# Expert weights fetched tile by tile, column-tiled expert products, a reordered start, and gathers, additions and stores batch by batch at the end

### Which function is being tuned?

```python
xn = layernorm(x)
# attention: q, k, v = lowrank(xn; U, V, b) per head
scores = einsum('bqhd,bkhd->bhqk', q, k) / DH ** 0.5
attn_out = einsum('bhqk,bkhd->bqhd', softmax(scores), v)
# mixture of experts
xf = (layernorm(xn) * ln_w + ln_b).reshape(-1, 128)
logits = xf @ router_w                         # (4096, 8)
top_idx, top_score = argmax(logits), sigmoid(max(logits))
for e in range(8):
    xe = xf * where(top_idx == e, top_score, 0)
    routed += (silu(xe @ gate_w[e]) * (xe @ up_w[e])) @ down_w[e]   # I = 256
shared = silu(xf @ sh_gate) * (xf @ sh_up) @ sh_down
out = x + attn_out + xn + routed + shared
```

### What does the change do?

An expert tile's weights are no longer all in SBUF: SyncE reads the tile's expert and fetches gate, up and down weights for two tiles ahead. The rows get the layer norm's scale and shift and their score on GpSimd (three operations a tile) ahead of the transposition. Gate and up are computed with the weights as the stationary operand, so that the hidden rows come out transposed already, and two transposes and a copy per tile go. All products of a tile are split in four column tiles of 32 (`mm4`). Tiles stand 8.6 steps apart in place of 9.1, with one stage less. At the end gathers go batch by batch, two steps apart, each batch is added and stored as soon as it is there. At the start the block mask is applied by VectorE to one factor alone, the second normalization moves from GpSimd to ScalarE, the zero fill waits until the first stacks have landed, and TensorE gets matmuls without a use (`keep_busy`) before the weights and after the projections. The routing moves from step -14 to step 3.

```diff
-    ROW = D + 2
+    ROW = D + 1
...
-    ROUTE = LOGITS + 1
-    RANK = place(ROUTE + 8, "rank", 0) + 1
-    TILE0, TILE_STEP = 86, 9.1
-    for k in range(NS + 2):
+    ROUTE = 3
+    RANK = place(ROUTE + 7, "rank", 0) + 1
+    TILE0, TILE_STEP = 86, 8.6
+    for k in range(NS + 1):
...
-    GATHER = AT["tile", NS + 1] + 4
-    GATHER_AT = {GATHER + 3 * t // 2: (t + NT - TB) % NT for t in range(NT)}
-    ADD = max(GATHER_AT) + 4
-    assert ADD < NGAP and AT["down", NCH - 1] < ADD
-    OUTS_BEFORE_ADD = len([j for j in range(NHALF_G) if AT["out", j] + 2 <= ADD])
+    WEIGHTS = RANK + 20
+    GATHER = AT["tile", NS] + 4
+    GATHER_AT = {GATHER + 2 * t: t for t in range(NT)}
+    ADD_AT = {GATHER + 2 * TB * (b + 1) + 3: b for b in range(B)}
...
+            sp.wait_ge(group_in[0], 16 * N_GROUP)
...
+            experts = {}
+
+            def load_gate_up(k):
+                experts[k] = sp.value_load(TEI[0:1, k:k + 1], min_val=0, max_val=E - 1)
+                for i, w in enumerate((gate_w, up_w)):
+                    sp.dma_start(WGU[:, k % 2, i * I:(i + 1) * I],
+                                 w[ds(experts[k], 1), :, :].rearrange("e d i -> d (e i)")).then_inc(wgu_in[k % 2], 16)
+
+            def load_down(k):
+                sp.dma_start(WD[:, k % 2, :, :],
+                             down_w[ds(experts.pop(k), 1), :, :].rearrange("e (c p) d -> p (e c) d", p=P)).then_inc(wd_in[k % 2], 16)
...
-                    if k == 0:
-                        sp.dma_start(WGU[:, :, 0:I], gate_w.rearrange("e d i -> d e i")).then_inc(w3_in, 16)
-                        sp.dma_start(WGU[:, :, I:2 * I], up_w.rearrange("e d i -> d e i")).then_inc(w3_in, 16)
-                        for c in range(IC):
-                            sp.dma_start(WD[:, :, c, :],
-                                         down_w[:, c * P:(c + 1) * P, :].rearrange("e p d -> p e d")).then_inc(w3_in, 16)
                 if kind == "gu" and k + 2 < NS:
-                    sp.wait_ge(misc_read, IX["gu", k] + 1)
+                    sp.wait_ge(xe_done, k + 1)
                     load_rows(k + 2)
-                if kind == "tile" and k >= 2:
+                    sp.wait_ge(misc_ps, IX["gu", k] + 1)
+                    load_gate_up(k + 2)
+                if kind == "tile" and k >= 1:
                     sp.wait_ge(misc_read, IX["tile", k] + 1)
-                    sp.dma_start(slot_y[(k - 2) * P:(k - 1) * P, :], YS[:, k % 2, :]).then_inc(ys_out[k % 2], 16)
-                if n == AT["tile", 0] - 3:
+                    sp.dma_start(slot_y[(k - 1) * P:k * P, :], YS[:, k % 2, :]).then_inc(ys_out[k % 2], 16)
+                    if k + 1 < NS:
+                        load_down(k + 1)
+                if n == WEIGHTS:
+                    sp.wait_ge(tile_expert, 1)
+                    for k in range(2):
+                        load_gate_up(k)
+                        load_down(k)
+                if n == AT["tile", 0] - 8:
...
-                sp.wait_ge(routed_add, b + 2)
+                sp.wait_ge(routed_add, b + 1)
                 sp.dma_start(out_t[:, b * TB:(b + 1) * TB, :], RES[:, b * TB:(b + 1) * TB, :]).then_inc(out_stored, 16)
+            sp.wait_ge(routed_add, B)
...
-            def normalize_twice(c):
-                normalize(c, 1, lambda j: ZALL[:, c * TC + j, 0:D]).then_inc(z_done, 1)
...
+            def scale_rows(k):
+
+                pool.wait_ge(xs_in[k % 2], (k // 2 + 1) * 16)
+                if k >= 2:
+                    pool.wait_ge(misc_ps, IX["tile", k - 2] + 1)
+                rows, score = XS[:, k % 2, 0:D], XS[:, k % 2, D:D + 1]
+                o.done(nc.gpsimd.tensor_tensor(XE[:, k % 2, :], rows, LNR[:, 0, :], ALU.mult))
+                o.done(nc.gpsimd.tensor_tensor(XE[:, k % 2, :], XE[:, k % 2, :], LNR[:, 1, :], ALU.add))
+                nc.gpsimd.tensor_scalar(XE[:, k % 2, :], XE[:, k % 2, :], score, None, ALU.mult).then_inc(xe_done, 1)
...
-                    pool.wait_ge(routed_add, 1)
+                    pool.wait_ge(routed_add, B)
...
+                if n == AT["tile", 0] - 3:
+                    pool.wait_ge(w_in, 16 * N_W)
+                    scale_rows(0)
+                if kind == "gu" and k + 1 < NS:
+                    scale_rows(k + 1)
...
-                            pool.wait_ge(ys_out[s], 16 * ((NS + 1 - s) // 2))
+                            pool.wait_ge(ys_out[s], 16 * ((NS + s) // 2))
                         pool.wait_ge(scat_out, 16 * NT)
                     pool.indirect_dma_start(out=ZALL[:, t, 0:D], out_offset=None, in_=slot_y[:, :],
-                                            in_offset=bass.IndirectOffsetOnAxis(ap=DSTI[:, t:t + 1], axis=0)).then_inc(yg_in, 16)
-                if n == ADD:
-                    pool.wait_ge(yg_in, 16 * NT)
-                    pool.wait_ge(misc_read, IX["down", NCH - 1] + 1)
-                    pool.wait_ge(o_done, OUTS_BEFORE_ADD)
-                    for b in (B - 1, *range(B - 1)):
-                        t = slice(b * TB, (b + 1) * TB)
-                        nc.gpsimd.tensor_tensor(RES[:, t, :], RES[:, t, :], ZALL[:, t, 0:D], ALU.add).then_inc(routed_add, 1)
+                                            in_offset=bass.IndirectOffsetOnAxis(ap=DSTI[:, t:t + 1], axis=0)).then_inc(yg_in[t // TB], 16)
+                if n in ADD_AT:
+                    b = ADD_AT[n]
+                    t = slice(b * TB, (b + 1) * TB)
+                    pool.wait_ge(yg_in[b], 16 * TB)
+                    pool.wait_ge(misc_read, IX["down", 2 * b + 1] + 1)
+                    pool.wait_ge(o_done, min(4 * (b + 1), OUTS_BEFORE_ADD))
+                    nc.gpsimd.tensor_tensor(RES[:, t, :], RES[:, t, :], ZALL[:, t, 0:D], ALU.add).then_inc(routed_add, 1)
...
+            def normalize_twice(c):
+                act.wait_ge(z_ready, c + 1)
+                for j in range(TC):
+                    last = nc.scalar.activation(ZALL[:, c * TC + j, 0:D], RES[:, c * TC + j, :], ACT.Identity,
+                                                bias=NEG[:, c, j:j + 1], scale=RSTD[:, c, 1, j:j + 1])
+                last.then_inc(z_done, 1)
...
+            normalize_twice(0)
             act.wait_ge(pre_out, 16 * 4)
             for piece in range(1, N_GROUP, 2):
                 load_piece(act, 0, piece)
+            for c in range(1, NCH):
+                normalize_twice(c)
...
                 if kind == "tile":
                     if k < NS:
-                        last = nc.scalar.activation(XET[:, :], PS[:, 7, 3 * P:], ACT.Identity, bias=LNC[:, 1:2],
-                                                    scale=LNC[:, 0:1])
-                    if 1 <= k <= NS:
-                        last = nc.scalar.activation(HRT[:, :], PS[:, 7, P:3 * P], ACT.Copy)
-                    if k >= 2:
-                        if k >= 4:
-                            act.wait_ge(ys_out[k % 2], (k // 2 - 1) * 16)
+                        last = nc.scalar.activation(XET[:, :], PS[:, 7, D:D + P], ACT.Copy)
+                    if k >= 1:
+                        if k >= 3:
+                            act.wait_ge(ys_out[k % 2], (k - 1) // 2 * 16)
                         last = nc.scalar.activation(YS[:, k % 2, :], PS[:, 7, 0:D], ACT.Copy)
                     last.then_inc(misc_read, 1)
                 if kind == "gu":
-                    nc.scalar.activation(THR[:, :], PS[:, 7, 0:I], ACT.Tanh, scale=XS[:, k % 2, D:D + 1]).then_inc(tile_th, 1)
+                    nc.scalar.activation(THR[:, :], PS[:, 7, 0:I], ACT.Tanh, scale=0.5).then_inc(tile_th, 1)
                 if kind == "nm":
...
+            dve.wait_ge(consts, 4)
+            dve.wait_ge(f_in, 16 * N_F)
+            for g in range(G):
+                last = nc.vector.tensor_tensor(FACBD[:, :, g, :, :], FAC[:, :, 0, g, :].unsqueeze(2).to_broadcast([P, 3, HG, DH]),
+                                               BLK[:, :].unsqueeze(1).unsqueeze(3).to_broadcast([P, 3, HG, DH]), ALU.mult)
+            last.then_inc(fac_bd, 1)
             normalize(0)
+            dve.wait_ge(wqkv_ps, 1)
+            nc.vector.tensor_tensor(WQKV[:, :, :].rearrange("p k (h d) -> p k h d", h=H),
+                                    PS[:, 7, 0:3 * DH].rearrange("p (k d) -> p k d", k=3).unsqueeze(2).to_broadcast([P, 3, H, DH]),
+                                    HEAD[:, :].unsqueeze(1).unsqueeze(3).to_broadcast([P, 3, H, DH]),
+                                    ALU.mult).then_inc(wqkv_ready, 1)
             moments(1)
-            dve.wait_ge(wqkv_ps, 1)
-            for g in range(G):
-                half = slice(g * HG * DH, (g + 1) * HG * DH)
-                last = nc.vector.tensor_copy(WQKV[half, :, half],
-                                             PS[half, 7, 0:3 * HG * DH].rearrange("p (k d) -> p k d", k=3))
-            last.then_inc(wqkv_ready, 1)
             normalize(1)
-            moments(2)
...
+            def take_logits():
+                dve.wait_ge(lg_ps, 1)
```

(119 more changed lines are left out.)

50 lines of the change are left out of this document (20 added, 30 removed).

### Where does the old version spend its time?

How to read it: one execution, slowest core, us unless ns; L and a number is a source line. 1 busy time by engine, 2 the same in 40 slices (tenths; PEclk the granted TensorE clock), 3 DMA queues, 4 the chain that set the end, 5 groups by cost and what they waited for, 6 DMA issues and landing times. The chain is left out here.

```text
span 640.3 us, 18871 instructions
## 1 busy us (share of the span) xinstructions
PE 557.4 (87%) x8111; PEld 265.4 (41%) x8111; DVE 426.2 (67%) x806; ACT 370.4 (58%) x533; POOL 213.4 (33%) x278
## 2 busy tenths in 40 slices
PE   3369889899999999999999999999999999999960
PEld 1135334444544454444444544444444444444420
DVE  4846798487876667777776657867677777776100
ACT  1312056655676766766667667665666656664750
POOL 6994646856031410300402403000000000105775
PEclk9779899899999999999999999999999999999995
DMA  6592242144200020222210201222200000001114
GB/s 145 145 291 51 82 119 67 52 130 119 64 23 15 15 64 17 66 72 76 73 39 14 65 14 50 73 73 64 64 19 14 15 15 19 9 7 35 52 51 135
DMA packets 44534, 40.25 MB, mean 63 GB/s; under 512 B 7267, under 2 KB 36515, under 8 KB 44451
## 3 DMA queue, kind: packets, MB, share of 16 engines
q1 hardware_dynamic: 39427, 33.85, 18.6%
q0 software_dynamic: 2048, 4.23, 2.2%
q10 hardware_dynamic: 2976, 0.96, 0.8%
HBM read 23.08 MB, written 15.67 MB: 61 GB/s over the span
## 5 line engine op out<-in xcount | busy, mean ns | idle before, releaser
L681 DVE TENSOR_REDUCE MXP<-PS 128x1 f32<-128x512 f32 x512 | 338.3, 687 | 156.6 <-PE PS L839 154.1
L554 ACT ACTIVATE U<-PS 128x1024 f32<-128x1024 f32 x256 | 256.9, 1026 | 103.7 <-PE PS L839 103.4
L839 PE MATMUL PS<-KS,QS 96*32 96x512 bf16 x2240 | 216.3, 390 | 27.0 <-DMA KS<-split_scr 15.8
L839 PE MATMUL PS<-QS,KS 99*32 99x512 bf16 x2048 | 156.7, 379 | 1.4 <-ACT U L554 1.0
L998 PE MATMUL PS<-U,VST 128*32 128x256 f32 x2048 | 155.2, 381 | 0.6 <-ACT U L554 0.6
L839 PEld LDWEIGHTS PS<-KS,QS 96*32 96x32 bf16 x2240 | 57.7, 95 | 149.7 <-DVE MXP L681 96.9
L998 PEld LDWEIGHTS PS<-U,VST 128*32 128x32 f32 x2048 | 64.2, 111 | 44.4 <-issue 6.3
L428 POOL TENSOR_TENSOR RES<-RES,U 128x256 f32<-128x256 f32 x16 | 11.6, 727 | 199.0 <-DVE U L816 199.0
L839 PEld LDWEIGHTS PS<-QS,KS 99*32 99x32 bf16 x2048 | 57.0, 97 | 44.6 <-issue 6.5
L401 POOL CAST NMP<-NMF 128x16 bf16<-128x16 f32 x48 | 9.8, 205 | 148.9 <-DVE NMF L688 146.8
L958 PE MATMUL PS<-WGU,U 128*128 x78 | 43.8, 644 | 6.3 <-ACT NMT L595 4.1
(11 more groups left out here) (128 smaller groups left out, 478.9 us busy)
## 6 DMA issues: line engine op xcount, KB each, us to landing
QS<-split_scr SPq DMA_DIRECT2D x48, 128.0 KB, 3.4
split_scr<-PARTS SPq DMA_DIRECT2D x14, 384.0 KB, 3.2
KS<-split_scr SPq DMA_DIRECT2D x42, 128.0 KB, 3.2
U<-slot_x SPq DMA_DIRECT2D x39, 65.0 KB, 1.8
slot_y<-U SPq DMA_DIRECT2D x39, 64.0 KB, 1.5
slot_x<-U SPq DMA_DIRECT2D x1, 2275.0 KB, 14.1
RES<-in_x_dram SPq DMA_DIRECT2D x8, 256.0 KB, 6.3
out_dram<-RES SPq DMA_DIRECT2D x3, 512.0 KB, 3.2
```

Of the source, the lines that this page charges most:

```text
L554: nc.scalar.activation(PR[:, (v % 2) * 2 + hp], PS[:, 2 * hp:2 * hp + 2, :], ACT.Exp, scale=SCALE).then_inc(p_done, 1)
L681: nc.vector.tensor_reduce(MXP[:, i % 2, j // 2, j % 2:j % 2 + 1], PS[:, 4 + j % 2, :], AX.X, ALU.max).then_inc(a_max, 1)
L839: last = mm(dst[cols], lhsT[:, cols], rhs, **flags)
```

### How fast was the old version?

| | |
|---|---|
| measured, median of 3 runs | 644.24 us (642.28 to 645.72) |
| profiled execution | 642.04 us, span 640.3 us |
| busy, share of the span | TensorE 87%, VectorE 67%, ScalarE 58%, GpSimd 33% |
| busy from 220 to 320 us | TensorE 95.34, VectorE 72.03, ScalarE 68.71, GpSimd 17.52 us |
| busy from 320 to 420 us | TensorE 96.41, VectorE 70.64, ScalarE 70.48, GpSimd 19.58 us |
| granted TensorE clock | 0.83 from 0 to 50 us, 0.94 from 50 to 130, 1.00 from 130 to 610 |
| VectorE row maximum, 512 of them | 687 ns each |
| ScalarE exponential, 256 of them | 1026 ns each |
| first score block starts, first unit of scores | 37.31 us, 84.1 us |
| zero fill of `slot_x`, 2275 KB | 14.1 us to landing |
| expert weights, each of 2 loads of gate and up, 1024 KB | 6.1 and 8.7 us to landing |
| last of the 32 gathers issued | 622.89 to 623.84 us |

### What happened to the run time?

Change in run time: -6.4%.

The kernel takes 602.89 us (601.81 to 603.29, 4 runs) against 644.22 us before. The ratio is 0.936 (95% interval 0.933 to 0.939). The profiled execution has a span of 601.5 us, that of before 640.3.

The account below looks back on a forecast made before the run. TensorE, busy 95 of every 100 us, was taken to set the pace through the middle. 644.2 less 25 (tiles), 11 (end) and 6 (start) gave 602 us, range 586 to 616.

Parts of the forecast that it names:

- Expert tiles: Middle of the kernel: 39 tiles fall from 96.3 to 67 us of TensorE time, 29 us less, counted as 25.
- VectorE close behind: Middle: VectorE, with a 0.69 us row maximum every step, then stands close behind TensorE, so 25 us counted, not 29.
- End: After the last attention matmul: earlier gathers, batches added and stored in turn, one addition and store left; about 11 us less.
- Start: TensorE's 15.75 us wait for first keys and queries shrinks; about 6 us less, partly paid back by ScalarE's new normalizing.
- a fill out of the way: Start: the 14.1 us zero fill, sharing DMA engines with the first loads, waits behind them; part of the 6 us.
- warm clock: Start: warm-up matmuls keep TensorE's clock up; part of the 6 us.
- The way to the other side: Expert tiles: each waits 1.5 us for weights or rows, 58 us over 39 tiles, time 660 us; chance of slower 0.04.

### Why was the prediction right in its sum and wrong in a part?

The forecast was 602 us, as 644.2 less 25 for the expert tiles, 11 for the end and 6 for the start; measured were 602.89 us. The main cause of the gain is the expert tiles' products, split in four column tiles: with full-array products in their place, and all else of the change kept, the kernel took 622.5 us, 19.6 us more.

- **Expert tiles, forecast 25 us: about right, for a reason only half seen.** The stretch from the first unit of scores to the last row-maximum block got 22.8 us shorter (504.3 to 481.5). With the tiles of before put back alone it was 504.4 us long and the kernel took 625.94 us. I had priced a tile by the busy time of its rows, 2.5 us before and 1.7 after, with the shared expert's column-tiled products as the model. By the same measure a tile came to 2.06 us, a gain of 16 us and not of the 29 that I worked out before rounding it down to 25. By the starts of the neighbouring rows a tile fell from 3.10 to 2.40 us, 0.70 us, and 39 of them would give 27 us. That the term came out near 22.8 us is in part two errors of price that cancelled. The sum counted the transposes that went and the tiling together. The runs show that the tiling is nearly all: fetched weights and no transposes, but full-array products, left a tile at 3.03 us and the stretch at 503.7 us. Against 3.10 us that is 0.07 us a tile, or 3 us for all, and TensorE's new waits for rows that GpSimd scales, at two tiles, took 5.0 us of that kernel (5.4 us in the changed one) and ate it up.
- **Why column tiles are cheaper here.** Attention's matmuls on both sides of a tile job are column-tiled. A full-array product behind them starts 0.54 us after their start, a column-tiled one 0.44. From there gate and up take 1.09 us to the next block in place of 0.87, and the down product with the row transposition takes 0.86 in place of 0.65. The Trainium skill, in "TensorEngine Tiling (Array Packing)", section "Tiling Modes", says that changing the tiling mode drains the engine. The rows agree in direction, but a drain can't be all of it. Of the 0.63 us per tile, 0.20 lie ahead of the two jobs' first products, where the mode changes. But 0.12 lie between the down product and the transposition behind it (0.55 us in place of 0.43), where both are full-array and no mode changes. What the rest is made of, no run here tells apart.
- **Busy time as a price.** The tile rows lost 16 us of busy time while the stretch lost 23. The Trainium skill, in "Perfetto Trace Analysis", section "Identifying the Most-Contended Engine", says that the busy share of matmuls is not a good measure of how close a kernel is to the roofline, because pipelined instructions look smaller in the trace. These numbers agree for the groups of rows. TensorE's own busy time over the stretch, in which overlapping rows count once, did fall by 24.3 us (475.7 to 451.4), close to the 22.8.
- **VectorE close behind, the reason for counting 25 of 29: not seen.** TensorE's idle time between the first unit of scores and the last row-maximum block hardly moved: 504.5 - 475.7 = 28.8 us before and 481.7 - 451.4 = 30.3 after. VectorE went from 72.0 to 77.0 us busy between 220 and 320 us and held up nothing new.
- **End, forecast 11 us from gathers, additions and stores batch by batch: right.** From the last row-maximum block to the end the time fell from 51.7 to 38.8 us, 12.9 less, all behind the last values matmul (21.5 to 8.6). With the old end put back the tail was 23.0 us again and the kernel took 616.18 us.
- **Start, forecast 6 us from a fill out of the way and a warm clock: wrong.** The first unit of scores came 3.1 us earlier, not 6, and neither reason holds. The step that failed was to read a 15.75 us wait for the stacks together with a 14.1 us fill as contention. The stack loads took 10.8 us from issue to first use with the fill right behind them, 11.0 with the fill held back, and undoing the hold left the time at 602.71 us.
- **The warm clock, the other half of that term: not seen either.** The granted clock from 10 to 20 us was 1.00 before, without warm-up matmuls, and 0.67 in the changed kernel with them. The second group of them ended some 11 us before the stacks were there, and the clock was at 0.50 from 36 to 44 us (0.70 before). No run leaves the warm-up matmuls out, so whether they helped or harmed stays open.
- **A wait that the start didn't need.** ScalarE's first evacuation waited 4.71 us for a load that only the expert tiles use. With that load on a semaphore of its own the first block came at 34.2 us and the kernel took 598.09 us. In six kernels without that change, alike up to the stack loads, it came anywhere from 35.1 to 38.6 us, latest where TensorE's projections ran slowest. So the semaphore's share is about 0.9 to 1.6 us, an estimate from the two of them with an equally fast second projection. By the same spread the changed kernel's first block at 38.6 us, 1.3 us later than before, doesn't show that the new start is slower.
- **What gained at the start instead: the routing, which my sum left out.** I had read its move from step -14 to step 3 and given it no price. Put back, the leading 48 steps took 48.4 us in place of 42.6 and the later ones 480.9 in place of 481.5: 5.8 us of leading time traded for 0.6. Between whole kernels it is less plain: that one took 604.97 us, 2.1 more, as its first block had come 2.7 us earlier. A part of the 5.8 us can also be the clock, which was 0.50 from 76 to 88 us there.
- **The way to the other side, weights or rows arriving late at every tile, didn't come about.** Each fetch landed in 2.1 to 2.3 us (median) and was issued one tile (down) or two tiles (gate and up) ahead. No wait of TensorE for the weights stands among its rows, and for late rows it waited at two tiles only, the 5.4 us above.

So the total was met in part by luck, by errors that cancelled. In the two profiled executions, 38.8 us apart, the tiles brought 2 us less than forecast and the end 2 more. The start brought 3.1 us: about 5 from the routing, which had no term in the sum, less some 2 for the rest. The 6 us were forecast for causes that show no gain. The medians lie 41.3 us apart, as the profiled execution of before took 642.04 us, 2.2 less than the median.

### What carries over to other kernels?

Where most matmuls of a stretch are column-tiled, try the same form for the odd jobs between them, even when their stationary operand has all 128 columns: 39 tiles of it were worth about 22 us here. No run shows what it would be worth between full-array neighbours. Price such a job by the distance from the row ahead to the row behind, in the trace, and not by its busy time. Small serial chains on VectorE belong where another engine sets the pace; and a load that few need shouldn't count on the semaphore that the first consumer of all waits for. Where the start runs at a clock that differs from kernel to kernel, one profile of each doesn't price a change of a few microseconds there.

### What did the runs show of the hardware?

- Between column-tiled neighbours, the four float32 products of 128 x 128 x 128 for gate and up took 0.87 us to the start of the next row as 16 column-tiled matmuls and 1.09 us as 4 full-array ones.
- Before the first stacks, one and the same part ran at two speeds: 16 records of the column-tiled projection took 1.92 us at a granted clock of 1.00, and 3.50 us in the changed kernel at 0.66 to 0.69, with TensorE on warm-up matmuls from 1.5 us on in both. What decides between them stayed open.
- Float32 indirect gathers on GpSimd, issued 1.26 us apart in bursts, ran beside the attention steps without a cost to them: the stretch to the last row-maximum block took 481.4 us with 4 of them in it and 481.5 with 18.
